# Values of four key groups by seven block products instead of eight, ahead of the attention rounds

## The diff under test

The values of groups 0 to 3 (value panels 0 and 1) are no longer made by `project_v` in rounds -2 to 1. For each pair of token tiles (u, u+2), u = 0 and 1, and the two halves of the width and the two panels, the 2x2x2 block product is done by seven products of 6 matmuls each instead of eight, by sums of weight blocks and differences of token blocks. The products stand in the prelude: two ahead of the first scores, two between them, ten after the keys and queries of group 1. VectorE makes the sums of the weight blocks (`value_sums`, in the last FFN pair) and of the token blocks (`mix_value_tokens`), ScalarE and VectorE their high and low parts; ScalarE keeps a whole copy of the normalised tokens (`keep_rows`), copies partial results between banks, and VectorE adds them. Value panel 1 is loaded ahead of the last down panel. The panels of output group 0 move from round -2 to round 0, the low parts of the query panels of groups 1 and 2 and of one output panel move from GpSimd to VectorE, and the bank of the attention's sum gets the residual (x_own) at the end of the prelude, as that bank now holds the turned queries of group 0 and the queries and keys of group 1 first. The diff, cut to its core:

```diff
-             12: [("q", 0, 0), ("q", 0, 1), ("v", 0), ("d", 6), ("k", 0)]}
+             12: [("q", 0, 0), ("q", 0, 1), ("v", 0), ("v", 1), ("d", 6), ("k", 0)]}
+VALUE_MIX = [(0, 1), (1, 1), (0, 2), (1, 2), (0, 6), (1, 6), (0, 7), (1, 7), (0, 5), (1, 5), (0, 4), (1, 4), (0, 3), (1, 3)]
+MIXED_GROUPS = 4
...
-    outs = [("o", i, 0), ("o", i, 1)] if 0 < i < NG - 2 else []
-    keys = [("k", g // 2)] if g % 2 == 0 and g < NG else [("o", 0, 0), ("o", 0, 1)] if i == -2 else []
-    values = [("v", g // 2)] if g % 2 == 0 and g < NG else []
+    outs = [("o", i, 0), ("o", i, 1)] if 0 <= i < NG - 2 else []
+    keys = [("k", g // 2)] if g % 2 == 0 and g < NG else []
+    values = [("v", g // 2)] if g % 2 == 0 and MIXED_GROUPS <= g < NG else []
...
-              {("q", 0, 0), ("q", 0, 1), ("v", 0), ("k", 0)} | {("o", g, 1) for g in range(1, NG - 2)} |
+              {("q", g, n) for g in range(3) for n in range(2)} | {("v", 0), ("k", 0)} |
+              {("o", g, 1) for g in range(NG - 2)} |
...
+        def bank_of(kind, g):
+
+            if (kind, g) == ("qt", 1):
+                return o_bank
+            if (kind, g) in (("qt", 0), ("q", 1), ("k", 1)):
+                return y_bank
+            return pj_bank[JOB[kind, g] % 2]
...
+            def keep_rows(idx):
+
+                a = idx % QT
+                act.wait_ge(n_lo_done, rows_to(idx))
+                for psum, ks in turn_parts(idx):
+                    src = psum[:, :].rearrange("p (k t r) -> p k t r", k=KT, t=QT)[:, ks, :, :]
+                    ins = act.copy(by_block(n_whole)[:, ks, :, a, :], src)
+                ins.then_inc(n_kept, 1)
...
+            def value_seed(unit):
+                act.wait_ge(value_mixed_done, value_mixed(unit, 1))
+                act.wait_ge(*((k_lo_done, 1) if unit else (q_rows_done, 2)))
+                act.copy(value_y(unit), value_x(unit)).then_inc(value_copied, 1)
+
+            def value_first_high(unit):
+                act.wait_ge(value_mixed_done, value_mixed(unit, 2))
+                if unit == 0:
+                    act.wait_ge(tokens_mixed, 8)
+                act.copy(v_hi[0][:, unit, :], value_x(unit)).then_inc(value_hi_done, 1)
...
-            act.wait_ge(x_added, 1)
-            act.copy(y_bank[:, :], x_own[:, :]).then_inc(y_seeded, 1)
-            for a in range(QT - 1):
-                n_high(QT + a)
+            n_high(QT)
+            n_high(QT + 1)
+            keep_rows(QT)
+            n_high(QT + 2)
             q_copy(0)
             n_high(2 * QT - 1)
+            high(("q", 1, 0))
             q_high(0)
-
-            for i in ROUNDS:
+            high(("q", 1, 1))
+            k_high(0)
+            keep_rows(QT + 1)
+            keep_rows(QT + 2)
+            keep_rows(QT + 3)
+            q_copy(1)
+            value_tokens_high(0)
+            value_seed(0)
+            value_seed(1)
+            exp(0, 3)
+            exp(0, 2)
+            value_first_high(0)
+            value_tokens_high(1)
+            value_first_high(1)
+            exp(0, 1)
+            exp(0, 0)
+            k_high(1)
+            q_high(1)
+            value_copies(6)
+            value_copies(7)
+            for panels in round_panels(-1):
+                for panel in panels:
+                    high(panel)
+            value_last_high()
...
+            def value_sums():
+                first, second = (raw[NUMBER["v", n] % RING][:, :].rearrange("p (k n) -> p k n", k=KT) for n in range(2))
+                s1, s2 = (halves(s12[:, n, :, :, :]) for n in range(2))
+                done = 4 * len(WINO)
+                for n in range(2):
+                    dve.wait_ge(raw_in[NUMBER["v", n] % RING], 16 * (NUMBER["v", n] // RING + 1))
+                dve.wait_ge(s12_low_done, len(WINO))
+                dve.tensor_tensor(s1, second[:, 0:2, :], second[:, 2:, :], ALU.add).then_inc(sums_done, 1)
+                dve.wait_ge(sums_done, done + 1)
+                dve.tensor_tensor(s2, s1, first[:, 0:2, :], ALU.subtract).then_inc(sums_done, 1)
+                dve.tensor_tensor(second[:, 0:2, :], first[:, 0:2, :], second[:, 0:2, :],
+                                  ALU.subtract).then_inc(sums_done, 1)
...
+            def mix_value_tokens(n):
+                b11, b21 = n_whole[:, 0:2, EARLY], n_whole[:, 2:, EARLY]
+                b12, b22 = n_whole[:, 0:2, LATE], n_whole[:, 2:, LATE]
+                t1, t2, t3, t4 = (vt_full[:, i, :, :] for i in range(4))
+                if n == 0:
+                    dve.wait_ge(y_done, QT)
+                    dve.wait_ge(n_kept, QT)
+                    dve.tensor_tensor(t1, b12, b11, ALU.subtract).then_inc(tokens_mixed, 1)
+                elif n == 1:
+                    dve.wait_ge(tokens_mixed, 5)
+                    dve.tensor_tensor(t2, b22, t1, ALU.subtract).then_inc(tokens_mixed, 1)
+                elif n == 2:
+                    dve.tensor_tensor(t3, b22, b12, ALU.subtract).then_inc(tokens_mixed, 1)
+                else:
+                    dve.wait_ge(tokens_mixed, 6)
+                    dve.tensor_tensor(t4, b21, t2, ALU.subtract).then_inc(tokens_mixed, 1)
...
+            low(("q", 1, 0))
             q_low(0)
+            low(("q", 1, 1))
+            k_low(0)
+            mix_value_tokens(0)
+            mix_value_tokens(1)
             dve.wait_ge(dist_in_sem, 16)
-
-            k_low(0)
-            for i in ROUNDS[1:]:
+            bias_max(0, 3)
+            bias_max(0, 2)
+            mix_value_tokens(2)
+            mix_value_tokens(3)
+            value_first_low(0)
+            value_tokens_low(0)
+            value_first_low(1)
+            bias_max(0, 1)
+            bias_max(0, 0)
+            value_tokens_low(1)
+            scale_probs(0)
+            k_low(1)
+            q_low(1)
+            value_late(0)
+            value_late(1)
+            low(("q", 2, 0))
+            value_early(0)
+            value_early(1)
+            low(("q", 2, 1))
+            value_last_low()
...
+            def value_product(unit, i):
+                dst = {1: value_x, 2: value_x, 3: value_y, 4: value_z, 5: value_y, 6: value_y, 7: value_z}[i](unit)
+                if i == 3:
+                    w_hi, w_lo = vs4_hi[:, :, :], vs4_lo[:, :, :]
+                elif i in (5, 6):
+                    w_hi, w_lo = vs_hi[:, i - 5, :, :], vs_lo[:, i - 5, :, :]
+                else:
+                    e, ks = {1: (0, slice(0, 2)), 2: (0, slice(2, KT)), 4: (1, slice(2, KT)), 7: (1, slice(0, 2))}[i]
+                    w_hi, w_lo = va_hi[e][:, ks, :], va_lo[e][:, ks, :]
+                if i <= 3:
+                    ks, tile = {1: (slice(0, 2), unit), 2: (slice(2, KT), unit), 3: (slice(2, KT), unit + 2)}[i]
+                    tokens = slice(tile * P, (tile + 1) * P)
+                    t_hi_part, t_lo_part = n_hi[:, ks, tokens], n_lo[:, ks, tokens]
+                else:
+                    t, tokens = {4: 3, 5: 0, 6: 1, 7: 2}[i], slice(unit * P, (unit + 1) * P)
+                    t_hi_part, t_lo_part = vt_hi[:, t, :, tokens], vt_lo[:, t, :, tokens]
+                for k in range(2):
+                    pe.matmul(dst, t_hi_part[:, k, :], w_hi[:, k, :], start=i == 1 and k == 0, stop=False,
+                              skip_group_check=True)
+                    pe.matmul(dst, t_hi_part[:, k, :], w_lo[:, k, :], start=False, stop=False, skip_group_check=True)
+                    ins = pe.matmul(dst, t_lo_part[:, k, :], w_hi[:, k, :], start=False, stop=k == 1 and i in (2, 3, 4),
+                                    skip_group_check=True)
+                ins.then_inc(value_mixed_done, 1)
...
+            def value_products(items):
+                for unit, i in items:
+                    if i == 1:
+                        ready(("v", 0))
+                        pe.wait_ge(n_kept, 2)
+                    elif i == 2:
+                        pe.wait_ge(value_copied, unit + 1)
+                    elif i == 6:
+                        pe.wait_ge(s12_low_done, len(WINO) + 1)
+                        pe.wait_ge(t_low_done, 3)
+                        pe.wait_ge(value_copied, unit + 1)
+                    elif i == 7:
+                        ready(("v", 1))
+                        pe.wait_ge(t_low_done, 4)
+                        pe.wait_ge(value_lo_done, unit + 1)
+                    elif i == 5:
+                        pe.wait_ge(value_copied, unit + 3)
+                    elif i == 4:
+                        pe.wait_ge(value_copied, unit + 5)
+                    elif i == 3:
+                        pe.wait_ge(s4_low_done, len(WINO) + 1)
+                        pe.wait_ge(value_added, unit + 1)
+                    value_product(unit, i)
...
+                elif e == 0:
+                    pe.wait_ge(value_lo_done, 2)
+                    pe.wait_ge(value_added, 4)
...
+            project_k(0)
+            project_q(1)
+            value_products(VALUE_MIX[:2])
+            score(0, 3)
+            score(0, 2)
```

(117 more changed lines are left out.)

167 lines of the change are left out of this document (112 added, 55 removed).

## The computation

```python
# x: (2, 512, 512); three residual steps
x = x + 0.5 * ffn(layernorm(x), ln_w, gate_w, up_w, down_w)   # inner width 1792
x = x + attn(layernorm(x), w_qkv, w_o)
x = x + 0.5 * ffn(layernorm(x), ln_w, gate_w, up_w, down_w)

# attn: 32 query heads in 8 groups of 4, one key and one value head of 128 per group
qkv = h @ w_qkv                    # 512 -> 32*128 + 8*128 + 8*128
scores = q @ k.T * 128**-0.5 - slope * sqrt(distance), causal
out = softmax(scores) @ v          # per head
return out @ w_o                   # 4096 -> 512
```

## Where the time went without the edit

| what | before |
|---|---|
| time, median of 3 runs | 293.21 us (293.14 to 328.45) |
| the profiled execution's own time | 295.21 us |
| its span on the slowest core | 293.5 us (cores: 290.3 to 293.5) |
| granted TensorE clock | 1.00 on seven cores, 0.994 on the slowest |
| TensorE busy | 287.1 us (98%) |
| VectorE busy | 191.3 us (65%) |
| ScalarE busy | 183.1 us (62%) |
| GpSimd busy | 130.9 us (45%) |
| chain that ended last | PE 95%, DMA 3% |

### Profiler output for the unedited kernel

The page is one execution under the profiler, slowest core; times in us unless marked ns, Lnnn a source line. Parts: engine busy times, 40 slices in busy tenths (PEclk is TensorE's granted clock), DMA queues, the critical chain, the costliest instruction groups (busy, mean ns, idle before and its releaser), DMA issues.

```text
span 293.5 us, 4631 instructions; the slowest of 8 cores (290.3 to 293.5 us)
## 1 busy us (share of the span) xinstructions
PE 287.1 (98%) x1722; PEld 254.9 (87%) x1722; DVE 191.3 (65%) x363; ACT 183.1 (62%) x364; POOL 130.9 (45%) x76
## 2 busy tenths in 40 slices
PE   7799999999999999999999999999999999999996
PEld 7698889898989999878989898898989898878885
DVE  4669999688695958873463635374546548367763
ACT  2357656456473756357785777758866758686741
POOL 3500024133333300239786097846956474479400
PEclk9799999999999999999999999999999999999999
DMA  6962443404242428202563338372756456258901
GB/s 156 310 216 72 147 141 137 143 9 143 74 143 74 143 71 284 77 0 100 190 190 127 113 107 284 113 221 91 253 155 202 157 145 213 74 149 248 299 22 36
DMA packets 12407, 42.78 MB, mean 146 GB/s; under 512 B 1376, under 2 KB 1632, under 8 KB 12384
## 3 DMA queue, kind: packets, MB, share of 16 engines
q1 hardware_dynamic: 12384, 42.47, 45.6%
HBM read 42.21 MB, written 0.26 MB: 145 GB/s over the span
## 4 chain that ended last, share of the span: by engine, by line
PE 95%; DMA 3%; ACT 0%; SPq 0%; DVE 0%; issue 0%
PE bank L1194 18%; PE bank L1195 18%; PE bank L1196 18%; PE bank L1296 6%; PE bank L1297 6%; PE bank L1298 6%; PE bank L1423 3%; DMA raw<-w_gu_dram 3%; PE bank L1458 3%; PE bank L1463 2%; PE bank L1459 2%; PE bank L1251 2%; PE bank L1438 1%; PE bank L1446 1%; PE bank L1382 1%; PE bank L1440 1%
## 5 line engine op out<-in xcount | busy, mean ns | idle before, releaser
L472 POOL TENSOR_TENSOR wq_lo<-raw,wq_hi 128x1024 fp32r<-128x1024 f32 x14 | 33.9, 2441 | 26.5 <-ACT wq_hi L564 24.5
L472 POOL TENSOR_TENSOR c_lo<-raw,c_hi 128x1024 fp32r<-128x1024 f32 x4 | 11.5, 2878 | 49.7 <-ACT c_hi L564 49.7
L1194 PE MATMUL bank<-d_hi,h_hi 128*128 128x512 f32 (+1 forms) x72 | 28.4, 394 | 0.0
L1195 PE MATMUL bank<-d_lo,h_hi 128*128 128x512 f32 (+1 forms) x72 | 27.8, 386 | 0.0
L1196 PE MATMUL bank<-d_hi,h_lo 128*128 128x512 f32 (+1 forms) x72 | 27.7, 384 | 0.0
L1023 DVE TENSOR_TENSOR pt_lo<-bank,pt_hi 128x512 fp32r<-128x512 f32 (+2 forms) x24 | 13.2, 555 | 13.1 <-ACT pt_hi L687 12.8
L1006 DVE CUSTOM_DVE_ANT_0 scores<-bank,dist 128x512 f32<-128x512 f32 (+3 forms) x32 | 14.4, 486 | 11.4 <-PE bank L1196 11.4
L678 ACT ACTIVATE scores<-scores,neg_max 128x512 f32<-128x512 f32 (+3 forms) x32 | 17.8, 557 | 6.3 <-DVE neg_max L1006 6.2
L472 POOL TENSOR_TENSOR gu_lo<-raw,gu_hi 128x1024 fp32r<-128x1024 f32 x6 | 16.5, 2764 | 7.2 <-ACT gu_hi L564 7.2
L1194 PE MATMUL bank<-wv_hi,n_hi 128*128 128x256 f32 x64 | 18.2, 284 | 0.0
L1196 PE MATMUL bank<-wv_hi,n_lo 128*128 128x256 f32 x64 | 18.1, 283 | 0.0
(11 more groups left out here) (244 smaller groups left out, 1010.9 us busy)
## 6 DMA issues: line engine op xcount, KB each, us to landing
raw<-w_gu_dram SPq DMA_DIRECT2D x23, 512.0 KB, 4.6
raw<-w_q_dram SPq DMA_DIRECT2D x16, 512.0 KB, 4.6
raw<-w_o_dram SPq DMA_DIRECT2D x16, 512.0 KB, 4.7
raw<-w_d_dram SPq DMA_DIRECT2D x14, 512.0 KB, 4.6
raw<-w_v_dram SPq DMA_DIRECT2D x4, 512.0 KB, 4.0
raw<-w_k_dram SPq DMA_DIRECT2D x4, 512.0 KB, 4.2
x_others<-x_dram SPq DMA_DIRECT2D x3, 256.0 KB, 7.8
raw<-w_gu_dram SPq DMA_DIRECT2D x2, 256.0 KB, 5.9
```

The source lines that it names most:

```text
L472: pool.tensor_tensor(lo, raw[w % RING][:, :], f(hi), ALU.subtract).then_inc(low_pool_done, 1)
L1194: pe.matmul(dst, w_hi, m_hi, start=first, stop=False)
L1195: pe.matmul(dst, w_hi, m_lo, start=False, stop=False)
```

## Timing with the edit

Change in run time: +4.7%.

The changed kernel took 307.42 us (median of 4 runs, 306.08 to 307.7) against 293.35 us: 14.1 us more, ratio 1.0471 with the 95% interval [1.0451, 1.0492]. One of the four runs before was a slow one of 328.45 us, and the ratio leaves it out.

The account below looks back on a forecast made before the run. TensorE was taken to bound the kernel in the prelude, so only matmuls removed or waits added there count: 293.2 - 1.4 saved + 0.7 of new waits = 292.5 us, range 291.4 to 294.6.

Parts of the forecast that it names:

- The saving, 12 matmuls at 0.12 us: Values of four groups on TensorE: 84 matmuls instead of 96, twelve fewer at 0.12 us each, worth 1.4 us.
- The other matmuls only change places.: All TensorE matmuls besides the twelve saved: moved to other places, with no time gained or lost.
- None in the rounds: Rounds of the attention, after the prelude: no new TensorE waits expected there.
- 0.7 us of waits in the prelude: New TensorE waits late in the prelude, at some products and at round 0's first turns and scores: about 0.7 us.
- VectorE and ScalarE would run nearly full and in a fixed order: Prelude: VectorE gets 12 us more, filling 21 us; ScalarE, at 4.49 of 5, gets some 7 and loses 3 to 4.
- the products that wait for copies and high parts: Prelude: products waiting for seeds behind the kept rows and for the token differences' high part, one expected place of new waits.
- a low part costs VectorE 1.22 us: Added work off TensorE: each panel's low part takes VectorE 1.22 us, a duration taken from the old profile.
- The clock: TensorE in the prelude: taken to run at the full granted clock.
- The other outcome named beforehand: Hand-overs to TensorE cost 1 us or more each, three of them 3 us, against 1.4 saved: 294.8 us.

## Afterwards

### Why the prediction was wrong

The forecast was 292.5 us in a range up to 294.6; measured were 307.4 us. The main cause: value matmuls that had covered waits were taken out of rounds 0 and 1 and put into the prelude. The prelude became longer by what they cost there, and the rounds did not become shorter. On core 0, 36 value matmuls more ahead of the scores of group 1 made these start 6.0 us later (4.3 us of matmuls and one wait of 1.8); the two rounds behind, with 24 matmuls (2.9 us) fewer each, took 2.5 us more each. TensorE, which had no wait of such length in this stretch, now waits five times, 9.5 us in all on the slowest core, and runs at half clock after three of the waits, which costs that core about 5.3 us more. The saved 1.4 us disappear in that. None of the waits stands before one of the new products; they stand before scores and before one turn of tokens.

- **The saving, 12 matmuls at 0.12 us.** Right. The new products start 0.12 us apart like the old ones.
- **"The other matmuls only change places."** This step failed. In rounds 0 and 1 the 24 value matmuls stood between the projection of the keys and the first score, which needs the keys' high and low part. Those take 1.6 us from the end of the projection, even with ScalarE free, and they were hidden behind 2.9 us of values. With the place empty they are paid in each of the two rounds. Two runs show it. The old kernel with 44 of these matmuls left out became 2.0 us faster and not 5.2, with two new waits of 1.35 us for the low part of the keys. In the changed kernel, with its other engines put in better order, 48 idle matmuls in the old places (5.7 us of work) made it no slower: 301.5 us against 302.2, and on a core at full clock 1.2 us slower.
- **"None in the rounds", and 0.7 us of waits in the prelude.** No row stood behind the 0.7, and the waits came to more than ten times that. Of the 9.5 us, 3.4 lie before round 1 and 6.1 at the starts of rounds 1 and 2. The order that the change gives ScalarE puts two casts of the output panels, which the change moves into round 0 and the prediction left out, with two of queries, ahead of the keys of round 0 (3.9 us of casts): the wait was 3.2 us there, and 1.6 where no casts were in the way. Behind it, VectorE made low parts of an output panel and of values ahead of the bias of the next scores, 1.3 us more. The prediction said that VectorE and ScalarE would run nearly full and in a fixed order, but did not go through that order for the rounds. And where it looked for the waits, at the products that wait for copies and high parts, there was none.
- **The durations from the old rows: a low part costs VectorE 1.22 us.** Right alone, wrong beside GpSimd. The change brings a GpSimd instruction beside a normalisation (2.57 in place of 0.55 us), one beside a low part of queries (3.18 in place of 1.22 us), and one beside two low parts of values (2.92 in place of 0.75 us). A wait of TensorE followed each, of 1.8, 1.6 and 1.3 us. With GpSimd's instruction held back until the tokens were normalised, the first was gone and the kernel took 305.0 us in place of 307.4. No run takes away the third alone; as the excess of 2.2 us is more than the 1.3 of the wait, it would by estimate have been enough to cause it.
- **What order can give back.** With the keys and the values of groups 2 and 3 first on ScalarE, GpSimd's low part of the value sums later, and one low part of queries back on GpSimd, the kernel took 302.2 us, 5.2 less, with the same products. So over a third of the loss was order and collision. The rest is not divided by a run into its parts; the trace of that kernel shows, on a core at full clock, 3.2 us of uncovered keys and 3.2 us of waits that the new order itself brought.
- **The clock.** It was at full speed in the rows of the prelude, and the prediction took that for all it forecast. After the waits single cores fell to the lower level, 1.2 of 2.4 GHz, and as the time is that of the slowest of eight cores, one such core is enough: spans ran from 301.3 to 305.6 us with the same instructions. The Trainium skill (TensorE: Matmul & The Clock Gate, part 1) says that the clock is set by how busy the engine has been; the rows agree, as in this stretch it fell only after a wait.
- **The other outcome named beforehand,** three hand-overs of 1 us or more and 294.8 us, had the right kind of loss, TensorE waiting for other engines, in a third of its size and mostly in the wrong place: 3 us where 9.5 came, and of these only 1.6 us, at the scores of round 0, stood at a hand-over that it named. Its 294.8 us lay outside the stated range itself.

### What to carry to other kernels

Before work is taken out of a place where TensorE is 100% busy, ask what that work was covering: look up what the next instruction needs, how long its chain over the other engines is from its last input, and count only what is longer than that. In a pipeline of rounds, write down the fixed order of each helper engine for the round as it will be, and put ahead what TensorE asks for first; here moved panels and postponed low parts stood ahead of it. When VectorE takes on instructions that read only SBUF, look what GpSimd does in those microseconds.

### What the hardware showed that was not expected

An instruction of VectorE that reads only SBUF looks as if held until GpSimd's instruction was over, and not just slowed (core 4). GpSimd's low part of the value sums ran from 125.69 to 128.05, and VectorE's normalisation, begun at 125.76, ended at 128.33. The low part of queries began at 151.31 beside a GpSimd low part that ended at 153.40, and ended at 154.49, 1.1 us later, which is nearly its whole 1.22 us. Two low parts of values began at 169.25 beside a GpSimd low part that ended at 171.55, and ended at 172.17, 0.6 us later, of their usual 0.75. It goes the other way too: that last GpSimd low part began while VectorE made the low part of an output panel, and took 3.34 us where one alone takes 2.4.

```profile
151.31 3.18 DVE L1001 TENSOR_TENSOR wq_lo<-raw,wq_hi 128x1024 fp32r<-128x1024 f32 x1
...
151.01 2.39 POOL L523 TENSOR_TENSOR wk_lo<-raw,wk_hi 128x1024 fp32r<-128x1024 f32 x1 [22.96 <-ACT wk_hi L626]
```

The clock of a core fell after a wait of only 1.8 us (core 4, at 129 to 131 us; windows with the busy time of TensorE's matmuls and weight loads, of VectorE, ScalarE and GpSimd, then the granted clock, the DMA share and GB/s), while core 0, with the same wait, kept the full clock:

```profile
127.00:129.00 2.00, 0.61 (x6) 0.61 (x7) 1.94 (x2) 0.40 (x2) 1.06 (x1) 1.00 0.00 0
129.00:131.00 2.00, 2.00 (x9) 1.54 (x8) 1.26 (x3) 2.00 (x6) 0.00 (x0) 0.65 0.00 0
131.00:133.00 2.00, 2.00 (x6) 1.57 (x5) 2.00 (x3) 0.95 (x2) 0.00 (x0) 0.50 0.19 43
```
